# First attention: two to four projection matmuls per tile in the tiles without row maxima, begun earlier, and their weights fetched earlier

**Profiler page.** The page is one execution under the profiler, slowest core; times in us unless marked ns, Lnnn a source line. Parts: engine busy times, 40 slices in busy tenths (PEclk is TensorE's granted clock), DMA queues, the critical chain, the costliest instruction groups (busy, mean ns, idle before and its releaser), DMA issues.

```text
span 3278.7 us, 62469 instructions; the slowest of 8 cores (3254.9 to 3278.7 us)
## 1 busy us (share of the span) xinstructions
PE 2906.1 (89%) x18848; PEld 1381.8 (42%) x18848; DVE 2122.5 (65%) x3072; ACT 1749.2 (53%) x3134; POOL 397.5 (12%) x248
## 2 busy tenths in 40 slices
PE   4878888886799999998788999999998999999998
PEld 2334444444344444443323444444444444444443
DVE  4565677776578565652478888888863568565642
ACT  4678666556345343331416878878876345443421
POOL 1111377773000000000000000000112000000000
PEclk8978889988899999999898999999989999999999
DMA  8555466684555464647200000000213355454645
GB/s 214 176 178 174 128 216 209 197 229 161 203 169 179 153 197 151 209 150 216 87 7 8 8 8 8 8 2 2 59 47 136 135 167 168 167 193 142 204 150 193
DMA packets 128013, 443.39 MB, mean 135 GB/s; under 512 B 15312, under 2 KB 15568, under 8 KB 127312
## 3 DMA queue, kind: packets, MB, share of 16 engines
q1 hardware_dynamic: 109072, 366.50, 33.9%
q0 software_dynamic: 18624, 72.88, 8.1%
HBM read 395.16 MB, written 58.72 MB: 138 GB/s over the span
## 4 chain that ended last, share of the span: by engine, by line
PE 58%; DVE 13%; ACT 10%; issue 10%; DMA 7%; DVEq 1%; SPq 0%; ACTq 0%; POOL 0%; POOLq 0%
PE PA L621 9%; PE PA L808 7%; PE PB L808 6%; PE PA L563 6%; PE PA L847 6%; PE PB L847 6%; PE PA L643 5%; PE PB L587 5%; ACT E L1037 4%; DVE mx L1291 4%; ACT sil L1084 3%; PE PB L556 2%; DVE rm L1467 2%; DVE tgb L1495 2%; PE PB L680 2%
## 5 line engine op out<-in xcount | busy, mean ns | idle before, releaser
L1037 ACT ACTIVATE E<-PA 128x512 bf16<-128x512 f32 (+3 forms) x1664 | 882.4, 576 | 337.0 <-PE PA L643 202.1
L1291 DVE TENSOR_REDUCE mx<-PB 128x2 f32<-128x1024 f32 (+3 forms) x787 | 895.1, 1157 | 253.1 <-PE PB L587 171.0
L643 PEld LDWEIGHTS PA<-Vp,E 128*128 128x128 bf16 x6272 | 362.8, 102 | 237.4 <-issue 101.1
L643 PE MATMUL PA<-Vp,E 128*128 128x65 bf16 x6272 | 420.9, 200 | 37.7 <-DVE OQ L1314 20.0
L621 PE MATMUL PA<-QA,KA 65*128 65x512 bf16 (+1 forms) x832 | 325.0, 411 | 54.3 <-ACT E L1037 41.3
L808 PE MATMUL PB<-xT,WGU 128*128 128x512 bf16 x1552 | 346.5, 380 | 13.0 <-ACT xT L944 6.4
L621 PE MATMUL PA<-QB,KB 128*128 128x512 bf16 (+1 forms) x832 | 297.8, 376 | 52.9 <-ACT E L1037 49.3
L808 PE MATMUL PA<-xT,WGU 128*128 128x512 bf16 x1520 | 339.5, 380 | 2.6 <-DVE tgb L1495 2.0
L587 PE MATMUL PB<-KA,QA 64*128 64x512 bf16 (+3 forms) x787 | 308.8, 392 | 33.3 <-DVE mx L1291 30.2
L563 PE MATMUL PA<-actT,WQK 128*128 128x512 bf16 x1024 | 311.6, 404 | 8.0 <-ACT QB L985 4.4
L587 PE MATMUL PB<-KB,QB 64*128 64x512 bf16 (+3 forms) x787 | 310.1, 394 | 0.0
(11 more groups left out here) (165 smaller groups left out, 3195.7 us busy)
## 6 DMA issues: line engine op xcount, KB each, us to landing
WGU<-wgu_t SPq DMA_DIRECT2D x254, 512.0 KB, 3.8
WD<-wd_t SPq DMA_DIRECT2D x128, 512.0 KB, 3.7
win<-wg POOLq DMA_DIRECT2D x35, 512.0 KB, 4.9
win<-wu POOLq DMA_DIRECT2D x32, 512.0 KB, 4.2
win<-wd POOLq DMA_DIRECT2D x32, 512.0 KB, 4.5
wgu_t<-wtr SPq DMA_DIRECT2D x64, 256.0 KB, 2.7
win<-wu SPq DMA_DIRECT2D x32, 512.0 KB, 4.7
win<-wd SPq DMA_DIRECT2D x32, 512.0 KB, 5.1
```

The source lines that it names most:

```text
L643: mm = pe.matmul(OV[:, j, 0:65], E[t % NE][:, j * 128:(j + 1) * 128], V4[:, kt, 2 * c + hl, 0:65], start=(kt == 0 and j == 0), stop=last, ...
L1037: act.activation(E[t % NE][:, c0:512], RB[bank_of["S", t]][:, c0:512], AF.Exp, scale=0.125).then_inc(S["exp"], 1)
L1291: dve.tensor_reduce(mx4[:, qt, :, ch], ps[:, :, 0:w], AXX, ALU.max).then_inc(S["aread"], 1)
```

**Old kernel.**

| what | value |
|---|---|
| time, median of 3 runs | 3287.56 us (3284.01 to 3351.26) |
| profiled execution, own time | 3280.22 us |
| its span, slowest core | 3278.7 us |
| spans of the 8 cores | 3254.9 to 3278.7 us |
| PE busy | 2906.1 us (89%) |
| DVE busy | 2122.5 us (65%) |
| ACT busy | 1749.2 us (53%) |
| POOL busy | 397.5 us (12%) |
| PE busy from 222 to 800 us (the loop of the first attention) | 477.97 of 578 us |
| DVE, ACT busy there | 404.15 us, 387.36 us |

**Computes.**

```python
x = x + attn_a(layernorm(x), gamma, beta, w_qkv)   # causal, 16 heads of 64, with a layernorm of its own
x = x + ffn(layernorm(x), w_gate, w_up, w_down)    # inner 4096, quantised activations and ternary weights
x = x + attn_b(layernorm(x), w_qkv, w_proj, b_proj)  # not causal
x = x + ffn(layernorm(x), w_gate, w_up, w_down)

# attn_a
qkv = jnp.einsum('bne,fe->bnf', xn, w_qkv)         # q and k: the projections of this study
q = to_heads(q) * d ** (-0.5); k = to_heads(k); v = to_heads(v)
sim = jnp.einsum('bhqd,bhkd->bhqk', q, k)
sim = jnp.where(causal_mask, neg, sim)
attn = jax.nn.softmax(sim, axis=-1)
out = jnp.einsum('bhqk,bhkd->bhqd', attn, v)
```

**Change tried.**

`p_due(True)` says in which tile of a pair's 80 the projection matmuls stand (`mm`: group k, first input chunk, number of chunks) and after which tile's exponential ScalarE copies the two halves out (`ev`). The new plan counts the tiles without row maxima ("quiet") in each head's 40:

| group of a head | matmuls before | matmuls after | bank held before | bank held after |
|---|---|---|---|---|
| 1st | tiles 18, 19, 20, 21, two each | tiles 8, 10, 12, 14, two each | 18 to 26 | 8 to 19 |
| 2nd | tiles 29, 30, four each | tiles 19, 21, 23, 25, two each | 29 to 35 | 19 to 30 |
| 3rd | tiles 33, 34, four each | tiles 28, 30, four each | 33 to 39 | 28 to 35 |
| 4th | tiles 37, 38, four each | tiles 34, 37, four each | 37 to 41 | 34 to 41 |

(Second head: the same plus 40.) The weights of pairs 2 and 3 are asked for ahead of fetch 50 and 74 instead of 56 and 80. Those of pairs 4 to 7 are asked for where they were.

```diff
@@ p_due
+    taken = [m * nb // 44 % nb for m in range(44)]
+    quiet = [i for i in range(nb) if (i + 74) % nb not in taken]
     for hl in range(2):
-        w2, w3 = 40 * hl + 12, 40 * hl + 24
-        for i in range(4):
-            mm[w2 + 6 + i].append((4 * hl, 2 * i, 2))
-        for h in range(2):
-            ev[w2 + 11 + h].append((4 * hl, h))
-        for j in range(3):
-            for i in range(2):
-                mm[w3 + 5 + 4 * j + i].append((4 * hl + 1 + j, 4 * i, 4))
+        for j, (w, n) in enumerate(((8, 2), (18, 2), (27, 4), (33, 4))):
+            k = 4 * hl + j
+            its = [i for i in quiet if i >= 40 * hl + w]
+            for ic, i in zip(range(0, NIC, n), its):
+                mm[i].append((k, ic, n))
             for h in range(2):
-                ev[w3 + ((8, 9), (12, 13), (15, 15))[j][h]].append((4 * hl + 1 + j, h))
+                ev[min(i + 2 + h, 40 * hl + 39)].append((k, h))
     return mm, ev
@@ gpsimd_prog
             for i in range(99):
-                if i in (56, 80):
-                    weight_qk(True, 2 if i == 56 else 3)
+                if i in (50, 74):
+                    weight_qk(True, 2 if i == 50 else 3)
                 fetch(i)
             integers()
```

**After the run.** New time over old: 0.994, so faster.

| | before | changed kernel |
|---|---|---|
| time, median of 11 runs each | 3287.56 us | 3277.47 us (lowest 3256.16) |
| ratio of the undisturbed runs | | 0.994, 95% interval 0.9922 to 0.9957 |
| pairs 0 to 5 of the tile loop, mean over cores | 491.9 us | 471.6 us |
| pairs 6 and 7, whose matmuls did not move | 129.8 us | 129.4 us |

The gain is 0.6%, about 20 us, and the 480 tiles of pairs 0 to 5 shortened by as much, 20.3 us. In some executions the cores of one die are granted a lower clock and take longer: the ratios leave such runs out, and the means leave out cores 4 and 5 of the changed kernel's profiled execution, which ran part of that loop at a granted clock of 0.81, and two such cores of a later run. Within the loop the other cores show 1.0 and 0.5 alone.

A forecast was written before the change was run, and what follows sets the result against it. The prediction took PE as busiest but not full, waiting for exponentials and row maxima. Terms of -9, -10 and +4 us summed to -15 us, likeliest time 3273 us, 8 times in 10 between 3252 and 3296.

The forecast's parts named there:

- The waits for exponentials: Tile loop, pairs 0 to 5: PE's waits for exponentials change by -9 us at gaps and +4 us for short waits.
- half of the 1.55 us gaps at the start of each head: PE's wait for an exponential as a head ends: half goes in each of twelve heads, about -9 us.
- short waits under a longer held score bank: First two groups' bank held 22 tiles instead of 14: one more wait like the 0.36 us one per head, +4 us.
- three quarters of the waits of the slowest core: Of PE's 41.5 us for exponentials and 14.8 us for maxima, about 31 and 11 us fall into the affected tiles.
- The waits for row maxima: Pairs 0 to 5: most of PE's waits for row maxima go with two matmuls each in tiles 8 to 14, about -10 us.
- first eighteen tiles as limited by VectorE: First 18 tiles of each head carry no projection, so PE runs ahead and waits for VectorE, as in the 1.03 us row.
- Pair 4's weights: They land at 379 us, first matmul moves from 389.77 to 380: no slack, costs at most 1 or 2 us.
- The earlier requests for pairs 2 and 3: Weights of pairs 2 and 3: the earlier fetches keep their lead; no size given.
- The strongest way to the other side: Two score banks over most of each head: four 0.36 us waits, 1.55 us gap stays, +17 us, 3299 us; no own chance.

**Why the prediction was right about the time and wrong about most of its reasons.**

The prediction was 3273 us, -15 us, within 3252 to 3296; the change measured 3277.47 us by the median of all runs and about -20 us by the ratio of 0.994. Size and direction held. The sum behind them did not, so that the time came out right is in good part luck: most of the gain (about 14 of 20 us, by the estimate below) came from a term that the sum did not have, and the largest of its own terms had the wrong sign.

**The main cause: TensorE's clock.** The prediction summed waits and never looked at the granted clock. Over pairs 0 to 5 PE was busy for 420.0 us before and 388.0 us after, with the same matmuls, and idle for 72.9 us before and 83.3 us after. The 32 us less of busy time are half of the 62.7 us by which the time at 1.2 GHz fell (128.4 to 65.7 us), as matmuls at half rate would give. Before, the first twenty tiles of the six first heads ran mostly at 1.2 GHz (72.9 of 101.8 us in the mean core; after the change 36.5 of 109.1 us) although PE was hardly idle (in one such stretch busy 21.52 of 21.70 us, clock 0.54); the projection matmuls now stand there from tile 8 on, and with the new plan in first heads alone the time at 1.2 GHz already fell by 54.7 us. That the clock sets the time of these tiles was shown without moving any matmul: when the score matmuls of the first heads read 128 rows instead of 65, the rest zeros, the time at 1.2 GHz fell by 86.3 us and the loop by 19.5 us against a kernel that writes the same zeros but reads 65 rows. At that rate (19.5 / 86.3 = 0.23 us per us) the change's 62.7 us are worth about 14 of its 20 us. This is an estimate; the controlled pair fixes that the clock matters and about how much.

**The rest is placement.** With 128 rows read in the first heads under either plan, the new plan was still 13.1 us faster than the old one, of which the 13.1 us less at 1.2 GHz explain about 3 at the same rate. With the new plan in second heads alone, where the clock had been high, those second heads shortened from 235.9 to 224.7 us; their time at 1.2 GHz fell by 9.6 us, which explains about 2 of these 11 us. How much of the 20 us it is can't be said closer than 6 to 10 us, since the two effects overlap: the new plan gained 20.3 us at 65 rows and 13.1 us at 128. In pairs 1 to 5, outside the pair that pays for writing the zeros, the new plan alone gained 17.3 us, the 128 rows alone 14.8 us, and both together 24.8 us.

**The waits for exponentials: the net right, its terms not.** The prediction took 9 us off for half of the 1.55 us gaps at the start of each head, and added 4 us for short waits under a longer held score bank, -5 us in all. Over the loop such waits fell from 49.2 to 45.0 us: -4 us. But in the first four tiles of each head they fell from 18.2 to 12.9 us only (one gap now 1.06 us), in tiles 24 to 27 from 13.7 to 3.2 us, which was not foreseen, and in all other tiles they rose from 17.3 to 28.9 us. That the net agrees is luck. That two groups no longer hold score banks at once is the likely reason for the falls, which was only argued. The prediction had also put three quarters of the waits of the slowest core from 222 to 780 us into pairs 0 to 5, about 31 us for exponentials and 11 us for maxima; by the trace it was 38.8 and 9.5 us.

**The waits for row maxima: wrong sign.** The prediction took 10 us off, because projections in tiles 8 to 14 would fill the time in which PE ran ahead of VectorE. They went from 11.9 to 27.9 us, +16 us; 14.9 us of them now fall in tiles 28 to 31, on core 3 one of 3.04 us. The step that failed was to take the first eighteen tiles as limited by VectorE in every head. Before, only 2.3 of the 11.9 us fell in first heads, where PE at 1.2 GHz was the limit. A PE that catches up at 2.4 GHz meets VectorE later: with the 128 rows alone, no matmul moved, the waits for maxima in first heads rose from 10.2 to 19.3 us against the kernel that writes the same zeros. Placement has a part as well: at 128 rows the new plan raised those in tiles 28 to 31 from 8.2 to 18.5 us. VectorE, for its part, now waits more often for GpSimd's products of the weight rounding, 16.2 us against 5.0 us before; on core 3 after the change, the larger of the two lines is

```profile
DVE wtr L1275 <- POOL w L1574: 14.8, 9, 2.5
```

and the same line before was

```profile
DVE wtr L1276 <- POOL w L1575: 1.6, 2, 0.9
```

That this is why the gains of the two heads don't add up (17.9 us with the new plan in first heads alone, 12.6 us in second heads alone, 20.3 us in both) was not tried and stays open.

**Pair 4's weights: right, a little small.** The prediction saw that their request stays where it was while the need moves ten tiles ahead, and gave 1 or 2 us for it. It costs 2.2 us on the mean core, 2.80 us on core 3. The earlier requests for pairs 2 and 3 by themselves changed nothing (ratio 1.0028, interval 0.9996 to 1.006).

**The strongest way to the other side** was four short waits of 0.36 us per head under the longer held bank. In part it came about: outside the first four tiles of a head and tiles 24 to 27 the waits for exponentials rose by 11.6 us, where it gave +17 us. It did not decide, as the other two places gave back 15.8 us and the clock more.

**What to carry to other kernels.**

Read the granted clock per stretch beside the busy share before summing waits: a stretch with PE 99% busy can be a stretch at 1.2 GHz, and then spreading other matmuls into it can be worth more than any gap closed (those here read all 128 rows; that this is why they raise the clock was not tried apart from their place). If matmuls that read few rows dominate a stretch, reading the full height over zeros made no matmul longer here (216 ns at the shortest, 634 at the longest, either way) and can be tried by itself; it took 20 tiles from 20.50 to 15.50 us. The zeros have to be written, though: in this loop that took back 12.4 of the 19.5 us. When PE gets faster, expect the next engine's waits to grow (11.9 to 27.9 us here), and book the gain net of them.

**What was not expected of the hardware.**

The clock of TensorE depended on how many rows the matmuls read, at the same count, order and number of columns: 65 rows in the score matmuls of a first head gave a clock of 0.58 over 20 tiles, 128 rows with zeros in the added ones gave 1.00, and over six pairs the mean time at 1.2 GHz fell from 147.1 to 60.8 us. The added rows are zeros, so the rise needed no other values in them. The cure was incomplete in pair 0, which still had 27.5 us at 1.2 GHz with 128 rows (41.7 us with 65 rows and the same zeros written); why stays open. And a lower clock costs less than its share: 86.3 us less at half rate shortened the loop by 19.5 us, as PE's idle time grew from 80.1 to 94.3 us meanwhile.
